# First mixture of experts: weight casts moved to the head of a pair, store targets to the pair's own turn, three unread products added on TensorE

## What was changed

On VectorE, the two casts of the next pair's weights move from the end of a pair to its head, each behind the first products of the expert with the same buffer parity. The target (`places`) is computed in the pair in which it is used, and the wait for the stores goes with it: it now asks for the stores of the turn before, two pairs back. On TensorE, three bf16 products of 128 x 128 by 128 x 512, which nothing reads, stand between the turned rows and the second products.

```diff
                     for m, u, v in both:
                         turn((v + 2) % TURN, u, i + (v + 2) // TURN)
+
+                    for _ in range(3):
+                        pe.matmul(bank[B_C][:], k.ones_bf[:], bc(k.ident_bf[:].unsqueeze(1), [P, 4, P]), start=True, stop=True)
                     pe.wait_ge(S("m0_y_weighted"), (i * TURN + 2 * pair) * SC + Y0)
...
             def mine_of(m, v, lap):
                 dve.wait_ge(S(f"m0_x{v}"), lap * 16 + 16)
-                dve.wait_ge(S(f"m0_stored{v}"), (lap + 1) * 16 * SC)
...
                 dve.tensor_reduce(found[:, v], mine[:, v].rearrange("p c (w n) -> p c w n", w=2), AX.X, ALU.add).then_inc(S("m0_found"), 1)
+
+            def places(m, v, lap):
                 dve.wait_ge(S("m0_found"), m + 1)
+                dve.wait_ge(S(f"m0_stored{v}"), (lap + 1) * 16 * SC)
                 dve.tensor_tensor(target[:, v], found[:, v, :, 1], k.spare[:], ALU.add).then_inc(S("m0_target"), 1)
...
                     both = [(i * TURN + v, v % 2, v) for v in (2 * pair, 2 * pair + 1)]
+                    for m, u, v in both:
+                        dve.wait_ge(S("m0_h"), m + 1)
+                        cast(u, (v + 2) % TURN, i * 2 + v // 2 + 1)
                     for m, u, v in both:
                         dve.wait_ge(S("m0_sg"), m + 1)
...
                     for m, u, v in both:
+                        places(m, v, i)
+                    for m, u, v in both:
                         lower(m + 2, u)
-                    for m, u, v in both:
-                        cast(u, (v + 2) % TURN, i * 2 + v // 2 + 1)
                     for m, u, v in both:
                         mine_of(m + 2, (v + 2) % TURN, i + (v + 2) // TURN)
```

## What the kernel has to compute

```python
xe = zeros((E, C, D)).at[eid, posc].add(where(valid, Xrep, 0))
h = silu(einsum('ecd,edi->eci', xe, W1)) * einsum('ecd,edi->eci', xe, W3)
ye = einsum('eci,eid->ecd', h, W2)
yrows = ye[eid, posc] * gflat[:, None]
out = yrows.reshape(-1, K, D).sum(axis=1)
out = out + silu(X @ sw1.T) * (X @ sw3.T) @ sw2.T
```

## Baseline

| | |
|---|---|
| median of three runs | 721.0 us |
| profiled execution, its own time | 720.37 us |
| its span | 718.6 us |
| PE busy | 585.8 us (82%) |
| DVE busy | 469.6 us (65%) |
| POOL busy | 333.8 us (46%) |
| mean granted TensorE clock | 0.917 |
| granted clock from 261 to 267 us and from 273 to 279 us | 0.70 and 0.72 |
| granted clock from 279 to 309 us | 1.00 |

### Profiler output for the unedited kernel

The page is one execution under the profiler, slowest core; times in us unless marked ns, Lnnn a source line. Parts: engine busy times, 40 slices in busy tenths (PEclk is TensorE's granted clock), DMA queues, the critical chain, the costliest instruction groups (busy, mean ns, idle before and its releaser), DMA issues.

```text
span 718.6 us, 15921 instructions
## 1 busy us (share of the span) xinstructions
PE 585.8 (82%) x4993; PEld 512.0 (71%) x4993; DVE 469.6 (65%) x1552; ACT 372.0 (52%) x919; POOL 333.8 (46%) x368
## 2 busy tenths in 40 slices
PE   6769999999973667625998950799999999999993
PEld 5557777776752566524887740699999999999993
DVE  4835688889875767744899972275564837557461
ACT  4547888888871336532444421365372735538250
POOL 3510245545544506640357775514555456455504
PEclk9969999999995879976999975699999999999998
DMA  8997011000000326744657422233526345252402
GB/s 297 349 387 279 18 50 48 17 9 13 13 8 11 93 66 201 209 154 152 236 140 137 102 61 65 68 124 44 166 48 155 103 92 166 39 161 52 95 9 29
DMA packets 55876, 80.20 MB, mean 112 GB/s; under 512 B 14502, under 2 KB 44418, under 8 KB 53776
## 3 DMA queue, kind: packets, MB, share of 16 engines
q1 hardware_dynamic: 41744, 62.41, 27.7%
q0 software_dynamic: 14080, 17.15, 11.5%
HBM read 44.03 MB, written 42.32 MB: 120 GB/s over the span
## 4 chain that ended last, share of the span: by engine, by line
PE 55%; DVE 17%; issue 11%; POOL 6%; DMA 5%; ACT 3%; POOLq 1%; DVEq 1%; SPq 0%; ACTq 0%
PE psum L1642 16%; PE psum L1666 16%; PE psum L444 3%; PE psum L537 3%; PE psum L463 2%; DMA shares<-m_yw,m_target 2%; PE psum L1263 2%; PE psum L1681 2%; PE psum L472 1%; DVE ha_q L778 1%; POOL rstd L388 1%; DVE ha_shift L641 1%; PE psum L490 1%; POOL table L1524 1%; POOL shares L1150 1%
## 5 line engine op out<-in xcount | busy, mean ns | idle before, releaser
L1620 POOL DMA_INDIRECT out<-m_yw,m_slots x48 | 73.6, 1534 | 95.1 <-DVE m_yw L1776 83.2
L826 POOL DMA_INDIRECT rows<-ha_row,ha_to x64 | 64.1, 1001 | 80.6 <-DVE ha_row L716 60.9
L1666 PE MATMUL psum<-m_w2h,m_hh 128*128 128x256 f32 x320 | 92.3, 289 | 0.3 <-DVE m_hl L1784 0.3
L1666 PE MATMUL psum<-m_w2h,m_hl 128*128 128x256 f32 x320 | 90.2, 282 | 0.0
L1666 PE MATMUL psum<-m_w2l,m_hh 128*128 128x256 f32 x320 | 90.0, 281 | 0.0
L569 ACT ACTIVATE ha_probs<-psum,ha_shift 128x128 f32<-128x128 f32 x256 | 73.9, 384 | 12.6 <-DVE ha_shift L641 12.2
L1784 DVE TENSOR_TENSOR m_hl<-m_hf,m_hh 128x644 fp32r<-128x644 f32 x64 | 53.0, 829 | 40.5 <-ACT m_hh L1730 38.6
L1724 ACT ACTIVATE m_hf<-psum 128x644 f32<-128x644 f32 x64 | 45.1, 705 | 65.3 <-PE psum L1642 65.3
L1609 POOL DMA_INDIRECT m_x<-z,m_slots x48 | 57.2, 1191 | 44.9 <-DMA m_slots<-table 32.7
L641 DVE TENSOR_REDUCE ha_shift<-psum 128x4 f32<-128x512 f32 x64 | 43.3, 683 | 33.7 <-PE psum L449 33.7
L1666 PEld LDWEIGHTS psum<-m_w2h,m_hh 128*128 128x128 f32 x320 | 60.6, 189 | 1.8 <-DVE m_hl L1784 1.7
(11 more groups left out here) (272 smaller groups left out, 1556.2 us busy)
## 6 DMA issues: line engine op xcount, KB each, us to landing
raw<-in_w SPq DMA_DIRECT2D x16, 1024.0 KB, 4.9
rows<-zeros SPq DMA_DIRECT2D x4, 2176.0 KB, 19.7
shares<-zeros SPq DMA_DIRECT2D x4, 2048.0 KB, 16.7
la_ac<-shares SPq DMA_DIRECT2D x16, 512.0 KB, 4.7
m_x<-rows SPq DMA_DIRECT2D x20, 272.0 KB, 2.7
m_raw<-in_moe SPq DMA_DIRECT2D x20, 192.0 KB
z<-la_z SPq DMA_DIRECT2D x16, 128.0 KB, 3.5
out<-la_base SPq DMA_DIRECT2D x16, 128.0 KB
```

The costliest lines, as they stand in the source:

```text
L826: pool.indirect_dma_start(out=k.rows0, out_offset=bass.IndirectOffsetOnAxis(ap=to[:, c_.par, n:n + 1], axis=0), in_=row[:, c_.par], in_off ...
L1620: pool.indirect_dma_start(out=k.out, out_offset=bass.IndirectOffsetOnAxis(ap=slots[0:n, c_.par, c, 0:1], axis=0), in_=yw[0:n, c, :], in_of ...
L1666: mm = pe.matmul(bank[B_Y + c % 2][0:n, 0:D], part[:, f, c * P:c * P + n], w[:, f], start=f == 0 and j == 0, stop=f == FC1 - 1 and j == 2)
```

## Expected

The loop was taken as bound by a ring through VectorE and TensorE. 721.0 less 3.5 (store waits) and 0.5 (shorter pairs, net) gave 717.0 us, range 714.6 to 719.8.

## Timing with the edit

The kernel needs nearly the same time, 0.37% less.

The changed kernel takes 717.89 us, the median of 20 runs (714.15 to 723.34), against 720.38 us for the kernel before, also of 20 runs. The ratio is 0.9963 with a 95% interval of 0.9946 to 0.9980: 0.37% faster, clear of the noise but small.

What follows compares the result with a forecast made beforehand.

Steps and rivals of the forecast that it cites:

- These waits vanish: VectorE's three waits for scattered rows to land, 4.8 us in sum, go because stores one pair older are asked for.
- Six pairs at 5.82 us gain 3.5 us: Six loop pairs at 5.82 us instead of alternating with 7.33 gain some 3.5 of the 4.8 us of store waits.
- a possible gain of up to 1 us more: On TensorE, if the unread products keep the clock up, the one later pair at the low clock gains up to 1 us.
- The loop is bound by a ring through VectorE and TensorE: First products, silu, hf, hl, lower parts, casts, next first products bound the loop; pairs take 5.82 or 7.33 us.
- A pair comes to about 5.65 us: Moving casts and targets on VectorE brings a pair to about 5.65 us: 1 us over the loop, 0.5 given back.
- busier DMA: GpSimd and busier DMA queues fall behind, the wait reappears at the targets, casts delay second products: 724 us; slower 0.07.
- The unread products are free, and hold up the clock: Three 512-column products on TensorE, estimated at 0.8 us, fit its idle 0.8 us a pair; keeping the clock up was conditional.
- the floor of a pair: GpSimd's scatters, 1.01 us each plus about 0.3 of issue, need some 5.3 us a pair, leaving little below 5.65.

## Review

### Why the prediction came out in its range, and which steps missed

The main cause of the gain is the moved store wait. With it alone the kernel took 715.76 us, 0.9964 of before (0.9946 to 0.9981), where the whole change has 0.9963. The casts at the head of a pair add nothing measurable as they stand: with them put back at the end the kernel took 716.44 us (0.9947 of before, 0.9929 to 0.9964), and seven pairs of the loop 41.02 us, where the whole change has 40.86. They make a faster ring, and late weights take it back.

What the moved wait took off the path is seen in the chain of the kernel before; pieces of it, over two pairs (start us, us, what):

```profile
272.63 3.93 DMA shares<-m_yw,m_target
...
276.75 0.25 DVE m_mine L1104
...
277.65 0.43 DVE m_hf L1119
...
279.12 0.73 PE psum L998 x4
...
280.33 1.21 ACT m_yw L1041 x3
...
285.71 3.96 DMA shares<-m_yw,m_target
```

- **"These waits vanish": right.** VectorE waited 4.8 us for scattered rows before and 0.0 after.
- **"Six pairs at 5.82 us gain 3.5 us": right only with the clock held up.** With the store wait moved alone, six of seven pairs took 5.81 to 5.83 us and the seven shortened by 2.55 us (44.44 to 41.89). One took 6.98 us at a granted clock of 0.72; its sixteen first products took 3.35 us instead of 2.19. With the three unread products beside the moved wait, and the casts left at the end, the clock stayed at 1.00 and the seven pairs shortened by 3.42 us (to 41.02). So the 3.5 us already needed the clock, which the prediction set apart as a possible gain of up to 1 us more.
- **"The loop is bound by a ring through VectorE and TensorE": incomplete.** With the store wait moved alone that ring does set the pace (5.82 us a pair). Before, the chain of waits ran over two pairs through GpSimd: scatter, landing (3.9 us), mine_of, hf, second products, yw, scatter, 13.08 us from one landing to the next (272.63 to 285.71), or 6.5 us a pair. With the casts moved and the store wait left in place, the kernel was 0.66% slower and the wait for stores grew to 6.9 us: a faster ring on VectorE gains nothing while the stores set the pace.
- **"A pair comes to about 5.65 us": mis-sized.** Undisturbed pairs take 5.19 us. The sum had the lower parts and targets on the ring; the chain runs from the second cast through hf, hh, hl and the second products straight into the next first products.
- **The step that failed: nothing in the sum asked when the next weights land.** Casts half a pair earlier need them earlier, and busier DMA was only feared at the targets. After the change VectorE waited 6.1 us for weights, which ate the 4.4 us that seven pairs would gain by 5.19 instead of 5.82: together they were 4.5 us longer than seven of 5.19, and the other 1.6 us of the wait lengthened no pair. The cause is SyncE: behind mine_of it issues two loads of rows and two of weights, one every 1.25 us, and the last lands about 4 us later. With the experts' numbers read once for a pair, ahead of the waits, and all else as in the change, the wait was 0.3 us, seven pairs took 36.70 us instead of 40.86, and the kernel 712.16 us, 0.9893 of before (0.9875 to 0.9910). With four buffers instead of two for the weights the wait was 7.3 us, as the order of the loads stayed. The Trainium skill, "DMA: Bandwidth & Descriptors", section "Anatomy of one DMA — SWDGE (gpsimd) path", says that the DMA engines wait for no semaphore, and that such a wait is held on the issuing sequencer ahead of dispatch. The trace agrees for SyncE: its queue waited 5.2 us in four waits for mine_of, and the loads of weights were issued behind those of rows, from 268.7 to 273.1 us.
- **"The unread products are free, and hold up the clock": right, with little to show in the time.** Three take 0.81 us (0.8 estimated), and with them TensorE still idled 8.0 us over eight pairs before the second products. With the casts back at the end that gap is gone, and they stand on the chain once, with 0.65 us. With the whole change but without them the clock fell to 0.72 and 0.75 in two stretches and seven pairs took 1.20 us more, yet that kernel's 716.32 us (0.9958 of before) is not above 717.89 (0.9963). The Trainium skill, "TensorE: Matmul & The Clock Gate", Part 1, has the clock follow how busy the engine has been; the trace agrees (1.00 with the products, 0.72 and 0.75 without). They are no guarantee: with the four buffers the clock fell to 0.58 in a stretch in spite of them.

So 717.0 us was near 717.89 by luck in part, as two errors met: the pair was faster than summed, and the weights took that back. The saving itself was 2.5 us (720.38 to 717.89), where 4.0 were summed.

### What to carry to other kernels

When work moves earlier, ask of each of its inputs when it lands, and follow that back to the queue that issues it: the issuing engine's own steps (here 1.25 us a load, a good third of it the reading of an address) can be the chain. Take the two-pair or longer rings from the chain of waits before summing a pair, since shortening a ring that another one overlays can even cost time. A change of several parts is worth taking apart: one part here carried the gain, and one small edit on a queue outside the diff was worth more than all of them.

### What the runs showed that was not expected

- Reading an expert's number on SyncE takes 0.27 us and 0.15 us more of register work, and it is paid per load. The Trainium skill, "DMA: Bandwidth & Descriptors", section "Latency and other measured facts", gives about 600 ns as the floor of a tensor_load. The trace has a median of 268 ns and a longest of 678 ns, and the measurement decides here.
- GpSimd issues a scatter every 1.28 us when it waits for nothing (0.97 busy, 0.30 issue), four of them in 5.1 us (5.3 were forecast as the floor of a pair). With the weights on time the pairs of 5.2 us stand right on that floor, as the chain shows.
